# Graph convolutions and experts on one core: partition sums by a product with ones, first rows loaded at another time

### What is the reference?

```python
row = concat([edge_index[0], loop]); col = concat([edge_index[1], loop])
deg = segment_sum(ones_like(row), row); dinv = rsqrt(deg); norm = dinv[row] * dinv[col]
def conv(x, W, b):                       # N = 3125 nodes, 50000 edges
    h = x @ W
    return segment_sum(h[col] * norm[:, None], row) + b
h = relu(conv(layernorm(x), W1, b1))     # 256 -> 512
h = relu(conv(h, W2, b2))                # 512 -> 512
h = relu(conv(h, W3, b3))                # 512 -> 512
x = x + (h @ Wfc + bfc)                  # 512 -> 256
# then: x = x + experts(layernorm(x)): top 1 of 8, capacity 489, 256 -> 1024 -> 256,
# relu between, and nan_to_num(y, nan=0.0, posinf=1e4, neginf=-1e4) on its result
```

### What was edited?

- Three reductions over partitions by GpSimd's `partition_all_reduce` (the two peaks and the flag) become a product with a matrix of ones, which gives a sum in place of a maximum. The scale needs only an upper bound of the peak near it, and the flag is cut to 1.
- The first block of x is loaded by ScalarE's queue once the last window of the adjacency is done, during the adjacency stage; the small constants and the padding rows move there too.
- Of each later layer's first block, the first piece gets a place of its own (`h_first`) and is loaded by SyncE in the midst of the layer before; the second is issued by ScalarE at the layer's end, the third by SyncE as before.
- The filler counts ahead of the layers become 4, 9 and 9 in place of 12, 44 and 44, with 9 more ahead of each peak's product, and 14 and 9 around the turning of the degrees.
- The reciprocal root of the variance is taken while the degrees are on their way.

```diff
-BUSY_BEFORE_AGG = (12, 44, 44)
+BUSY_BEFORE_ROOTS = (14, 9)
+BUSY_BEFORE_PEAK = 9
+BUSY_BEFORE_AGG = (4, 9, 9)
...
         @block.scalar      # adjacency
...
                 act.activation(stage[:, w % STAGE, 0:SC], win_ps[:, w % WBUF, 0:SC], ACT.Copy).then_inc(win_out, 1)
+            act.wait_ge(win_ready, RING + NW)
+            for i, (a, b) in enumerate(zip(CUTS, CUTS[1:])):
+                full = min(b, NT - 1)
+                act.dma_start(h_in[:, a:full, :], io["x"][a * P:full * P, 0:P]
+                              .rearrange("(t p) f -> p t f", p=P)).then_inc(h_landed[i], 16)
+            act.wait_ge(pads_set, 6)
+            act.dma_start(h_in[0:LAST, NT - 1, :], io["x"][(NT - 1) * P:N, 0:P]).then_inc(h_landed[NPIECE - 1], 16)
             act.wait_ge(roots_set, 1)
             act.activation(vroot[:, :], var[:, :], ACT.Sqrt).then_inc(roots_set, 1)
...
+            keep_busy(BUSY_BEFORE_ROOTS[0])
             pe.wait_ge(edges_in, 144)
             pe.transpose(deg_ps[:, SC + 1:SC + 1 + NT], deg_cols[0:NT, :], ident[0:NT, 0:NT]).then_inc(deg_added, 1)
+            keep_busy(BUSY_BEFORE_ROOTS[1])
...
         @block.vector      # adjacency
+            dve.wait_ge(roots_set, 2)
+            reciprocal_root(var, vroot, rstd)
             dve.wait_ge(deg_added, 3)
             dve.tensor_copy(deg[:, :], deg_ps[:, SC + 1:SC + 1 + NT]).then_inc(roots_set, 1)
             dve.wait_ge(roots_set, 4)
+            reciprocal_root(deg, root, dinv)
...
         @block.sync        # convolutions
+                    if g == 6 and layer < 2:
+                        for place in range(3):
+                            sp.wait_ge(h_stored[place], 16 * len(range(place, layer * NT + CUTS[1], 3)))
+                        sp.dma_start(h_first, h_dram[0, :, 0:CUTS[1], :]).then_inc(h_landed[0], 16)
...
         @block.gpsimd
-                if layer < 2:
-                    pool.wait_ge(peak_row, layer + 1)
-                    pool.partition_all_reduce(peak_all[:, :], peak_1[:, :], P, RMAX).then_inc(peak_found, 1)
...
         @block.scalar
                 if layer:
+                    act.wait_ge(z_ready, layer * NT)
+                    act.wait_ge(pads_out, 16)
+                    for place in range(3):
+                        act.wait_ge(h_stored[place], 16 * len(range(place, (layer - 1) * NT + CUTS[2], 3)))
+                    act.dma_start(h_in[:, CUTS[1]:CUTS[2], :],
+                                  h_dram[0, :, CUTS[1]:CUTS[2], :]).then_inc(h_landed[1], 16)
                     act.wait_ge(scale_set, layer)
...
         @block.tensor
+                if layer < 2:
+                    keep_busy(BUSY_BEFORE_PEAK)
+                    pe.wait_ge(peak_row, layer + 1)
+                    pe.matmul(peak_sum, ones_f[:, :], peak_1[:, :], start=True, stop=True).then_inc(peak_found, 1)
...
         # experts
-            pool.wait_ge(bad_row, 1)
-            pool.partition_all_reduce(bad[:, 1:2], bad[:, 0:1], P, RMAX).then_inc(bad_found, 1)
...
-            dve.tensor_copy(t["bad_i"][:, :], bad[:, 1:2]).then_inc(bad_set, 1)
+            dve.tensor_scalar(t["bad_i"][:, :], banks[:, 7, 0:1], 1.0, None, ALU.min).then_inc(bad_set, 1)
...
+            pe.wait_ge(bad_row, 1)
+            pe.matmul(banks[:, 7, 0:1], t["ones_f"][:, :], bad[:, 0:1], start=True, stop=True).then_inc(bad_found, 1)
```

More of the change, by code:

```diff
@@ L115, in build @@
         t["ident16"] = sb("ident16", [P, P], F16)
+        t["ones_f"] = sb("ones_f", [P, P], F32)
+        t["h_in"] = t["work"][:, 0:3200].rearrange("p (t f) -> p t f", t=NT)
+        t["pad_rows"] = t["work"][:, 13312:13312 + H]
         for name, shape, dt in (
@@ L120, in build @@
             ("root2", [P, NT], F32), ("rstd2", [P, NT], F32), ("newton2", [P, NT], F32), ("peak", [P, NT], F32),
-            ("peak_1", [P, 1], F32), ("peak_all", [P, 1], F32), ("expo", [P, 3], I32),
+            ("peak_1", [P, 1], F32), ("expo", [P, 3], I32),
             ("prob", [P, NT], F32), ("weight", [P, NT], F32), ("finite", [P, NE * ST], F32),
@@ L139, in build @@
         t["rows_saved"], t["x_shown"] = sem("rows_saved"), sem("x_shown")
+        t["pads_set"], t["pads_out"] = sem("pads_set"), sem("pads_out")
+        t["h_landed"] = [sem(f"h_landed_{i}") for i in range(NPIECE)]
         free_words, at = t["AT"][:, :, :].rearrange("p t n -> p (t n)").bitcast(F32), 0
@@ L241, in adjacency @@
         deg_dram = t["deg_dram"]
[L242 to L246, removed]
+        h_in, pad_rows, pads_set, h_landed = t["h_in"], t["pad_rows"], t["pads_set"], t["h_landed"]
+        deg = area(NT)
+        root = area(NT)
+        vroot = area(NT)
+        var = area(NT)
+        newton = area(NT)
         win_ps = ctx.enter_context(nc.psum_tensor("win_ps", [P, WBUF, 512], F32))
@@ L280, in _ @@
             sp.wait_ge(consts_set, 11)
+            sp.wait_ge(pads_set, 1)
+            sp.dma_start(t["h_dram"][:, LAST:P, NT - 1, :].rearrange("k p f -> p k f"),
+                         pad_rows[LAST:P, :].rearrange("p (k f) -> p k f", k=4)).then_inc(t["pads_out"], 16)
             for d in range(NT):
@@ L327, in _ @@
             pool.memset(AT[:, :, SQ * SC:NP], 0.0).then_inc(consts_set, 1)
+            pool.memset(pad_rows, 0.0).then_inc(pads_set, 1)
+            pool.memset(t["ones_f"][:, :], 1.0).then_inc(pads_set, 1)
+            pool.memset(t["scale"][:, 0, 0:1], 1024.0).then_inc(pads_set, 1)
+            pool.memset(t["scale"][:, 0, 1:2], 1.0 / 1024.0).then_inc(pads_set, 1)
+            pool.memset(t["peak"][:, :], 0.0).then_inc(pads_set, 1)
             pool.wait_ge(consts_set, 11)
             for d in range(NT):
+                if d == NT - 1:
+                    pool.wait_ge(win_ready, RING + NW)
+                    pool.memset(h_in[:, NT - 1, :], 0.0).then_inc(pads_set, 1)
                 for q in range(WPT):
@@ L444, in _, with reciprocal_root @@
             dve.tensor_scalar(var[:, :], mean_var[:, :, 1], 1e-5, None, ALU.add).then_inc(roots_set, 1)
[L445 to L451, removed]
+            def reciprocal_root(value, near, r):
+                then(dve.reciprocal(r[:, :], near[:, :]))
                 then(dve.tensor_tensor(newton[:, :], r[:, :], r[:, :], ALU.mult))
@@ L457, in _ @@
                                               op0=ALU.add, op1=ALU.mult))
+            dve.wait_ge(deg_added, 1)
+            dve.tensor_scalar(deg_rows[0:SQ, :], deg_ps[0:SQ, 0:SC], 1.0, None, ALU.add).then_inc(deg_added, 1)
+            dve.wait_ge(roots_set, 2)
+            reciprocal_root(var, vroot, rstd)
+            dve.wait_ge(deg_added, 3)
+            dve.tensor_copy(deg[:, :], deg_ps[:, SC + 1:SC + 1 + NT]).then_inc(roots_set, 1)
+            dve.wait_ge(roots_set, 4)
+            reciprocal_root(deg, root, dinv)
+            then(dve.tensor_tensor(rstd[:, :], rstd[:, :], dinv[:, :], ALU.mult))
         @block.scalar
@@ L553, in _, with keep_busy @@
             mm.then_inc(deg_added, 1)
+            def keep_busy(count):
+                for _ in range(count):
+                    pe.matmul(prep_ps[:, 0, 0:P], ident[:, :], ident[:, :], start=True, stop=True)
+            keep_busy(BUSY_BEFORE_ROOTS[0])
             pe.wait_ge(edges_in, 144)
             pe.transpose(deg_ps[:, SC + 1:SC + 1 + NT], deg_cols[0:NT, :], ident[0:NT, 0:NT]).then_inc(deg_added, 1)
+            keep_busy(BUSY_BEFORE_ROOTS[1])
 def convolutions(nc, io, t):
@@ L568, in convolutions @@
         h_dram, agg_dram = t["h_dram"], t["agg_dram"]
-        h_in = work[:, 0:3200].rearrange("p (t f) -> p t f", t=NT)
+        h_in = t["h_in"]
+        h_first = work[:, 12736:12736 + CUTS[1] * P].rearrange("p (t f) -> p t f", t=CUTS[1])
+        assert 9600 + N <= 12736 and 12736 + CUTS[1] * P <= 13312
         parts = [work[:, a:a + 3200].bitcast(F16).rearrange("p (c t f) -> p c t f", c=2, t=NT)
@@ L582, in convolutions @@
         y_ring = work[:, 6656 + 3 * H:6656 + 5 * H].rearrange("p (r n) -> p r n", r=2)
-        pad_rows = work[:, 13312:13312 + H]
         agg_in_behind = (0, 10624 + 4 * GN - 9600, N)
@@ L590, in convolutions @@
         h3t_parts = t["h3t_parts"]
-        peak, peak_1, peak_all, expo = t["peak"], t["peak_1"], t["peak_all"], t["expo"]
+        peak, peak_1, expo, ones_f = t["peak"], t["peak_1"], t["expo"], t["ones_f"]
         banks = ctx.enter_context(nc.psum_tensor("banks", [P, 8, 512], F32))
-        pads_set, pads_out = sem("pads_set"), sem("pads_out")
-        h_landed = [sem(f"h_landed_{i}") for i in range(NPIECE)]
+        peak_sum = banks[:, 7, 0:1]
+        pads_out, h_landed = t["pads_out"], t["h_landed"]
         hi_set, parts_set = sem("hi_set"), sem("parts_set")
@@ L645, in _ @@
                         sp.wait_ge(parts_set, NPIECE * n)
-                    if layer == 0:
+                    if layer == 0 and j:
                         for i, (a, b) in enumerate(zip(CUTS, CUTS[1:])):
@@ L650, in _ @@
                                          .rearrange("(t p) f -> p t f", p=P)).then_inc(h_landed[i], 16)
```

(20 more changed lines are left out.)

### What did one profiled run look like?

How to read it: one execution, slowest core, us unless ns; L and a number is a source line. 1 busy time by engine, 2 the same in 40 slices (tenths; PEclk the granted TensorE clock), 3 DMA queues, 4 the chain that set the end, 5 groups by cost and what they waited for, 6 DMA issues and landing times. The chain is left out here.

```text
span 1530.6 us, 23593 instructions
## 1 busy us (share of the span) xinstructions
PE 1396.6 (91%) x7325; PEld 847.1 (55%) x7326; DVE 702.7 (46%) x1978; ACT 412.3 (27%) x687; POOL 199.9 (13%) x232
## 2 busy tenths in 40 slices
PE   3887888879999999999999999999979997799996
PEld 1222222225556755555558755555538886798895
DVE  7999989875003611010114311010105776577674
ACT  2134555441003401010114301010103333146452
POOL 1000000000002200000014100000004332233431
PEclk9999988889999999999999999999999998699998
DMA  0114656533204622010326322010326532145441
GB/s 14 36 51 78 98 90 92 93 74 83 63 31 129 178 86 81 4 42 0 108 78 194 118 86 80 5 42 0 108 72 225 153 107 87 54 133 187 142 132 42
DMA packets 131613, 133.08 MB, mean 87 GB/s; under 512 B 11797, under 2 KB 123538, under 8 KB 130395
## 3 DMA queue, kind: packets, MB, share of 16 engines
q1 hardware_dynamic: 127451, 123.68, 29.5%
q0 software_dynamic: 4096, 8.56, 1.8%
HBM read 69.07 MB, written 46.58 MB: 76 GB/s over the span
## 5 line engine op out<-in xcount | busy, mean ns | idle before, releaser
L1108 PE MATMUL banks<-AT,work 128*128 (+2 forms) x2254 | 430.5, 352 | 0.0
L1108 PEld LDWEIGHTS banks<-AT,work 128*128 (+1 forms) x2254 | 219.1, 97 | 210.3
L511 PE MATMUL win_ps<-work 128*128 128x391 f16 x776 | 206.9, 378 | 67.4 <-DVE work L393 56.0
L816 DVE TENSOR_SCALAR work<-banks,scale 128x446 f32<-128x446 f32 x30 | 20.5, 682 | 479.3 <-PE banks L1114 355.8
L393 DVE TENSOR_SCALAR work<-work 128x391 f16<-128x391 f16 x776 | 206.9, 321 | 0.0
L1125 PE MATMUL banks<-AT,work 128*128 128x446 f16 (+1 forms) x1050 | 199.0, 352 | 0.0
L937 ACT ACTIVATE work<-banks,scale 128x447 f32<-128x447 f32 (+1 forms) x40 | 25.3, 634 | 524.3 <-PE banks L1114 371.1
L511 PEld LDWEIGHTS win_ps<-work 128*128 128x128 f16 x776 | 71.0, 117 | 164.5 <-DVE work L393 98.9
L1125 PEld LDWEIGHTS banks<-AT,work 128*128 128x128 f16 x1050 | 102.0, 97 | 96.5
L786 POOL TENSOR_TENSOR agg_lo<-work,agg_hi 128x512 fp32r<-128x512 f32 (+3 forms) x75 | 80.8, 1080 | 539.1 <-ACT agg_hi L954 531.9
L486 ACT ACTIVATE work<-win_ps 128x391 f16<-128x391 f32 x200 | 97.3, 498 | 186.1 <-PE win_ps L511 186.0
(11 more groups left out here) (211 smaller groups left out, 1572.2 us busy)
## 6 DMA issues: line engine op xcount, KB each, us to landing
AT<-work SPq DMA_DIRECT2D x200, 97.8 KB, 3.3
AT<-in_L_ffn_w SPq DMA_DIRECT2D x16, 1024.0 KB, 5.6
h_dram<-work SPq DMA_DIRECT2D x48, 256.0 KB, 2.5
work<-agg_dram SPq DMA_DIRECT2D x24, 512.0 KB, 4.3
agg_dram<-work SPq DMA_DIRECT2D x40, 223.0 KB, 2.7
work<-h_dram SPq DMA_DIRECT2D x8, 1088.0 KB
agg_dram<-work SPq DMA_DIRECT2D x30, 223.5 KB, 3.0
rows_dram<-AT SPq DMA_DIRECT2D x24, 256.0 KB
```

Source lines behind the costliest of these rows:

```text
L511: return pe.matmul(win_ps[:, q % WBUF, 0:SC], dst_hot, src_hot[:, 0:SC], start=first, stop=last, skip_group_check=True)
L1108: pe.matmul(banks[:, c, 0:CS[c + 1] - CS[c]], parts[n % 2][:, part, bass.ds(d, 1), :].rearrange("p a f -> p (a f)"), AT[:, bass.ds(d, 1), ...
```

### What were the times without the change?

| | |
|---|---|
| time, median of 3 (lowest to highest) | 1522.07 us (1521.96 to 1535.42) |
| profiled execution: its time, its span | 1532.49 us, 1530.6 us |
| TensorE matmul (PE), busy | 1396.6 us, 91% |
| VectorE (DVE), busy | 702.7 us, 46% |
| ScalarE (ACT), busy | 412.3 us, 27% |
| GpSimd (POOL), busy | 199.9 us, 13% |

### Faster or slower?

Change in run time: -1.3%.

The kernel after takes 1507.53 us in the median of 4 runs (1501.22 to 1516.43), beside 1522.93 us before (4 runs, 1521.96 to 1535.42). The ratio is 0.9869 with a 95% interval of 0.9827 to 0.9912: faster by 1.3%.

The account below looks back on a forecast made before the run. TensorE runs nearly the whole span, so only places where it has no real work can gain: 9 + 5 + 1 = 15 us off 1522.07, so about 1507 us, range 1500 to 1515.

Parts of the forecast that it names:

- The one for the layer changes: At the two changes of layer: TensorE starts 5 us earlier, less half a microsecond; 4.5 us, twice, 9 us.
- the one for the end: Behind the last expert: a product gives the flag before 1519.3, the last scatter sets the end, perhaps 5 us earlier.
- the one for the start: Start of the first convolution: loading x ahead could save 2 to 3 us, counted as 1 us.
- 0.48 against 0.50: Whole kernel: chance 0.48 of faster by over 1%, against 0.50 of within 1%.
- The fear of a slow load issue on ScalarE: Layer changes: ScalarE issues a load before it scales, and piece two may land late; half a microsecond taken off.
- this collision: Start of the first convolution: x's 1.5 MB move during the degrees' DRAM round trip, on the same engines; 1 us counted.
- ScalarE's issue of these loads ahead of its roots: Start of the first convolution: ScalarE issues x's loads ahead of its square roots; with the shared engines, 1 us counted.

### Why was the prediction right?

The total was right: 1507 us was forecast and 1507.5 us measured. The sum behind it had three terms. The one for the layer changes (9 us) was right, the one for the end (5 us) was right in kind and too small, and the one for the start (1 us) had the wrong sign; a fourth saving of 7.3 us, in the last layer, was not in it at all. By the traces the terms come to 19.4 us and not 15, so that the forecast fell within 0.5 us of the median is luck. That the kernel would be faster by about 1% is not: the two terms that it had right in kind make 17.2 of the 19.4 us. Whether the gain would be over 1% it left open (0.48 against 0.50); the ratio says 1.3%, the medians alone 1.0%.

**The main cause.** The kernel is 1.3% faster because GpSimd no longer changes its configuration for a reduction (14.4 us in the traces: 7.3 ahead of the last layer's products and 7.1 at the end), and because the first rows of h no longer arrive last at the layer changes (10.1 us). Against that, the start became 4.7 us longer. Leaving out the adjacency stage, whose clock varies from run to run, the traces are 19.4 us apart. With the reductions alone replaced by products the kernel before got 14.8 us shorter from ScalarE's last window copy on; with the old loads put back the kernel after got 11.3 us longer there, 10.1 of them at the two layer changes; and with x no longer loaded early the stretch at the start got 4.4 us shorter.

**The layer changes: right.** The prediction said that the rows of h, and not the peak, end last there, and put the gain at 4.5 us each. It was 5.05 and 5.04 us. With the old loads and the new product both gaps were back at 10.1 us; with only the peak's reduction back on GpSimd they were 6.4 and 5.1 us. The fear of a slow load issue on ScalarE, for which half a microsecond was taken off, did not come true: the issue took 0.37 us. Why the rows came last before is told at the end of this document.

**The end: right in kind, too small.** The prediction had "perhaps 5 us" for the flag, held back by the last scatter's landing. The end shrank by 7.1 us, from 13.8 to 6.7. The scatter is indeed the last link now, but what follows it (3.5 us) is no longer than what followed the flag before (4.0 us). So of the 7.3 us that the flag comes sooner, nearly all were won. The price of the reduction was nearly all invisible: 5.7 us of "issue" before it ran for 0.38 us. The Trainium skill, GPSIMD Engine Reference, section 2.1 Instruction dispatch, says that the first call to a freshly loaded kernel (a routine of GpSimd's own) pays a load of about 6 us with no instruction in the profile; the trace agrees, with 5.7 us at the end and 6.1 us of idle "issue" time ahead of the first peak.

**The last layer: missed.** The prediction counted the reductions only where they stand. But GpSimd changes back as well, and that takes as long. The trace before has a change of configuration (MODIFY_POOL_CONFIG) at 1139.76 us, at the first `tensor_tensor` of the last layer, and TensorE waits 9.2 us there. In layer 1 the same change back falls at 522.50 us, some 250 us before GpSimd is wanted, and costs nothing. In the last layer two memsets that wait for the end of the aggregation stand between the reduction and the first `tensor_tensor`, and the change comes behind them. That is worth 7.3 us, the largest single line of the table, and it follows the reductions in every kernel run: the gap is 1.95 us in all six without a peak on GpSimd, and 9.2 and 9.75 us in the two with it; only in these two does the trace show a change of configuration there. The place is argued from the trace alone: no run moved the two memsets, or put an ordinary operation ahead of them, which might hide the change with the reductions kept.

**The start: wrong in sign.** The prediction counted 1 us gained. The stretch from the last window's copy to the first aggregation product grew from 12.2 to 16.8 us. Two things made it. First, 1.5 MB of x move while the degrees are stored to DRAM and loaded back: from the store's issue to the load's took 6.65 us, against 1.38 us when x was not loaded ahead and 1.51 us when it was loaded behind the degrees (1.53 us in the kernel before). The prediction named this collision, and priced it too low. It also blamed ScalarE's issue of these loads ahead of its roots; that took 5.1 us, but the roots of the variance were done at 328.5 and the degrees came at 332.6, so it delayed nothing. Secondly, TensorE stood idle for 4.7 us meanwhile, its clock then read 0.51 over the next 6.5 us (the lower level, 1.2 GHz, for nearly all of it), and the nine fillers behind the turning took 4.21 us and not 2.27, ending 2.4 us behind VectorE. Without these nine, and the 14 ahead of the turning, the stretch was 2.5 us shorter. The clock over that stretch, after, as PEclk third from the right:

```profile
332.60:339.10 6.50, 6.19 (x27) 5.83 (x27) 2.35 (x10) 0.73 (x2) 0.00 (x0) 0.51 0.01 1
```

**Why the total fitted.** The terms came to 19.4 us and the medians are 15.4 us apart. The difference between the two lies within the variation of the runs: one and the same kernel's spread over 15 us (1501.2 to 1516.4), with its mean clock. The ratio, 0.9869, is what 19.4 us would give too (1 - 19.4 / 1523 = 0.987); its interval allows 13.4 to 26.3 us. That the early end of that stage in the profiled execution after is chance and not the change is argued from this spread, and from the other five kernels with the same window loop, in which it ended anywhere from 323.2 to 336.9 us; it was not shown by an experiment of its own.

### What carries over to other kernels?

An operation that makes GpSimd change its configuration can be paid for twice: ahead of itself, and ahead of the next ordinary operation, which may stand a whole layer later. It costs time only where another engine waits, so look for "issue" idle time of 6 to 8 us on GpSimd, and at what stands between the two. Data that will be needed at once behind a reduction should be loaded before it, into a place of its own, but a large load should be issued behind a small round trip over DRAM on the critical path and not ahead of it: that made 6.6 us here. Filler products belong ahead of a wait, and those behind the last real product of a stage can hold the stage's end, above all when an idle stretch has let the clock fall.

### What did the runs show of the hardware that was not expected?

A 12.2 KB store to DRAM, on SyncE's queue, needed 6.65 us from its issue until the load that waits for it was issued, while ScalarE's queue moved 1.5 MB, and 1.38 us without. The DMA view of the 12 us behind the last window, after and then with x not loaded ahead (mean busy share of the 16 DMA engines, in 40 slices):

```profile
DMA  0005693469999999999999999982110001000000
```

```profile
DMA  0000018300010000300000000000000000159114
```

A queue of its own did not shield the store. Ahead of it on SyncE's queue stood the store of the last window (97.8 KB), which landed 5.9 us behind its issue beside x and 2.9 us behind it without. The degrees' store, eight packets by the trace, was issued at 324.45; its first packet moved at 328.29, right behind the landing of that window's store (328.22), and the other seven from 329.62 to 330.17, as x's transfer ran out. The Trainium skill, DMA: Bandwidth & Descriptors, section Queues, rings and completion order, says that each DMA engine takes turns between the queues it has work for. The trace agrees in so far as both queues' packets moved in the same microseconds. What a small store must wait by that rule is not worked out here, and no run tells how the 5.3 us more divide between x's packets and the window's store.

The trace also shows why the first rows of h arrived so late at a layer change. Right ahead of their load, SyncE issues the store of the last tile, which has 53 rows (106 KB). Its 212 packets moved one behind another from 520.72 to 526.48 us, while a full tile's store of 256 KB landed in 2.4 us (median). The load of the first rows behind it took 3.50 us to issue, from 520.31 on; 120 of its 128 packets moved by 525.23, and the last eight only from 526.51 on, when the store was through. The rows had landed at 527.18. The DMA view of 521 to 524.5 us, before, shows nearly idle engines, at 23 GB/s in the mean; SyncE's queue held 6.9% of 16 engines, about one engine's worth:

```profile
DMA  0001000000000900000000000000000000000001
q1 hardware_dynamic: 122, 0.06, 6.9%
```

With the old loads put back into the changed kernel it was the same: the store's last packet at 526.35, the load's last eight from 526.38 on. In the kernel after, that store is as slow (515.28 to 520.25), but the first rows no longer stand behind it, and the second piece, on ScalarE's queue, had landed at 515.62. No run changed the store itself, so that it held the rows is read from the order of the packets. Why the load's issue took 3.50 us is open.
